# Turning softmax probabilities with VectorE block transposes and SBUF-to-SBUF transfers in place of TensorE transposes

## The edit

The eight TensorE transposes of each step, their uses of the stage banks and the two reads of each are gone. VectorE transposes the 128 x 1024 probabilities in blocks of 32 x 32 into `blocks`; after each second step (a pair) 16 transfers on the sync queue move blocks of 32 partitions, in runs of 64 fp32 numbers, to their partitions in `pt_raw`. The queries are dealt to the tiles in a new order, so that `u` and `r_bias` are read and made by tile. Normalisation goes from VectorE to ScalarE. The high and low part are now split from `pt_raw` (SBUF), one operation of 128 x 1024 each, a step before the value products that use them, and those are a step later than before. The load of the next `x` goes from the sync queue to ScalarE's, and the last four value products come after the last step.

```diff
-MIDDLE = {0: [("u", 2)], 1: [("u", 3), ("v", 0), MEAN], 2: [("v", 1)], 3: [("v", 2), VAR],
-          4: [("v", 3)], 5: [("u", 0)], 6: [("u", 1)], 7: []}
+MIDDLE = {0: [("u", 2)], 1: [("u", 3), MEAN], 2: [("v", 0)], 3: [("v", 1), VAR],
+          4: [("v", 2)], 5: [("u", 0)], 6: [("u", 1)], 7: [("v", 3)]}
...
+    Q32 = 32
+    QUADS = P // Q32
+    MOVES = QUADS * QUADS * 16
+    PAIRS = T // 2
+    UNITS = T
...
-        pt_hi = sb("pt_hi", [P, 2, T, HALF], F32R)
-        pt_lo = sb("pt_lo", [P, 2, T, HALF], F32R)
+        pt_hi = sb("pt_hi", [P, 2, 2, HALF], F32R)
+        pt_lo = sb("pt_lo", [P, 2, 2, HALF], F32R)
...
+        blocks = sb("blocks", [P, 2, T, QUADS, 2 * Q32])
+
+        pt_raw = sb("pt_raw", [P, 2, T, HALF])
...
+        def by_tile(ap):
+            return ap.rearrange("p (i s r) -> p s i r", s=TH, r=Q32)
...
+            def move_pair(b, m):
+
+                h, slot = m // 2, m % 2
+
+                sp.wait_ge(turned, b * T + 2 * m + 2)
+                for i in range(QUADS):
+                    at = slice(i * P + slot * 2 * Q32, i * P + (slot + 1) * 2 * Q32)
+                    for j in range(QUADS):
+                        sp.dma_start(pt_raw[j * Q32:(j + 1) * Q32, h, :, at],
+                                     blocks[i * Q32:(i + 1) * Q32, slot, :, j, :]).then_inc(moved[m], 16)
...
+            def batch(b, first=False):
+                move_pair(b, 0)
                 if not first:
-                    for h in range(2):
-                        store(b - 1, h)
-                        sp.dma_start(resid[:, h], x_dram[b, :, :, h * HALF:(h + 1) * HALF]).then_inc(resid_in[h], 16)
+                    store(b - 1, 0)
+                move_pair(b, 1)
+                if not first:
+                    load_resid(b, 0)
+                move_pair(b, 2)
+                if not first:
+                    store(b - 1, 1)
+                move_pair(b, 3)
+                if not first:
+                    load_resid(b, 1)
...
-            def turn_tile(b, s, part_of):
-
-                pe.wait_ge(probs_ready, b * T + s)
-                for q in range(2):
-                    stage_bank(stage_use(b, ("turn", s, q), part_of))
-                    dst = bank_of(("turn", s, q), part_of)
-                    for j in range(4):
-                        at = (4 * q + j) * P
-                        mm = pe.transpose(dst[:, j * P:(j + 1) * P], probs[:, (s + 1) % 2, at:at + P], ident[:])
-                    mm.then_inc(turned, 1)
-
             def value_product(b, s, part_of):
 
-                quarter, h = (s + 3) % 4, 0 if s in (0, 5, 6, 7) else 1
-                if s == 5:
-
-                    pe.wait_ge(stage_read, stage_use(b, ("v", 3), part_of) + 1)
+                n, quarter = b * UNITS + s - 6, (s - 6) % 4
+                slot = s % 2
+                if s == 6:
+                    pe.wait_ge(stage_read, stage_use(b, ("v", 2), part_of) + 1)
                     if part_of != "first":
-
                         pe.wait_ge(out_ready, b * 4)
...
+                pe.wait_ge(pt_lo_done, n + 1)
+                for j in range(2):
+                    t = 2 * quarter + j
...
+            def turned_high(b, s):
+
+                n, slot = b * UNITS + s - 5, (s - 5) % 2
+                h, quarter = (0 if s in (0, 5, 6, 7) else 1), (s - 5) % 4
+                if quarter == 0:
+                    landed = (b + 1 if s == 5 else b) * MOVES
+                    act.wait_ge(moved[2 * h], landed)
+                    act.wait_ge(moved[2 * h + 1], landed)
+                if not isinstance(n, int) or n >= 2:
+                    act.wait_ge(pv_done, n - 1)
+                act.activation(pt_hi[:, slot], pt_raw[:, h, 2 * quarter:2 * quarter + 2, :], ACT.Copy).then_inc(pt_hi_done, 1)
...
+            def normalise(b, s):
+                act.wait_ge(inv_done, b * T + s + 1)
+                act.activation(probs[:, s % 2, :], probs[:, s % 2, :], ACT.Copy,
+                               scale=row_inv[:, s % 2:s % 2 + 1]).then_inc(normed, 1)
...
+            def turned_low(b, s):
+                n, slot = b * UNITS + s - 5, (s - 5) % 2
+                h, quarter = (0 if s in (0, 5, 6, 7) else 1), (s - 5) % 4
+                dve.wait_ge(pt_hi_done, n + 1)
+                dve.tensor_tensor(pt_lo[:, slot], pt_raw[:, h, 2 * quarter:2 * quarter + 2, :], pt_hi[:, slot].bitcast(F32),
+                                  ALU.subtract).then_inc(pt_lo_done, 1)
+
+            def turn(b, s, first):
+                m, slot = s // 2, (s // 2) % 2
+                if s % 2 == 0 and (not first or m >= 2):
+
+                    dve.wait_ge(moved[(m + 2) % PAIRS], (b + 1 if m >= 2 else b) * MOVES)
+                dve.wait_ge(normed, b * T + s + 1)
+                at = slice((s % 2) * Q32, (s % 2 + 1) * Q32)
+                dve.transpose(blocks[:, slot].rearrange("p t j r -> p (t j) r")[:, :, at],
+                              probs[:, s % 2, :].rearrange("p (j r) -> p j r", r=Q32)).then_inc(turned, 1)
...
                     row_max(b, s)
-                    if not first or s > 0:
-                        turned_low(b, s, part_of)
-                    normalise(b, s)
-                    if not first and s in (0, 4):
+                    if not first or s >= 5:
+                        turned_low(b, s)
+                    invert(b, s)
+                    if not first and s in (1, 5):
                         finish(b - 1, s // 4)
+                    if s == 2 and not last:
+                        centre(b + 1, 0, stage_use(b, MEAN, part_of))
+                    turn(b, s, first)
```

More of the change, by code:

```diff
@@ L87, in attention_block @@
     assert KC == 2 and T == STEPS and HALF == Q and B % 2 == 0
-    assert PER_BATCH % 2 == 0 and all(len(uses) % 2 == 0 for uses in USES.values())
+    assert all(len(uses) % 2 == 0 for uses in USES.values())
     x_dram = x.rearrange("b (k p) w h -> b p k (w h)", p=P)
@@ L176, in attention_block @@
         inv_done = sem("inv_done")
-        probs_ready = sem("probs_ready")
+        normed = sem("normed")
         turned = sem("turned")
+        moved = [sem(f"moved{m}") for m in range(PAIRS)]
         pt_hi_done = sem("pt_hi_done")
+        pt_lo_done = sem("pt_lo_done")
         pv_done = sem("pv_done")
@@ L212, in store, with load_resid @@
                 sp.dma_start(out_dram[b, :, :, h * HALF:(h + 1) * HALF], resid[:, h]).then_inc(stored[h], 16)
[L214 to L221, removed]
-                if not first:
-                    for h in range(2):
-                        store(b - 1, h)
-                        sp.dma_start(resid[:, h], x_dram[b, :, :, h * HALF:(h + 1) * HALF]).then_inc(resid_in[h], 16)
+            def load_resid(b, h):
+                sp.wait_ge(stored[h], b * 16)
+                sp.dma_start(resid[:, h], x_dram[b, :, :, h * HALF:(h + 1) * HALF]).then_inc(resid_in[h], 16)
+            def batch(b, first=False):
+                move_pair(b, 0)
+                if not first:
+                    store(b - 1, 0)
[8 more added lines that the diff above has]
+                    load_resid(b, 1)
             batch(0, first=True)
-            with sp.Fori(0, B // 2 - 1) as pair:
+            with sp.Fori(0, B // 2 - 2) as pair:
                 batch(pair * 2 + 1)
                 batch(pair * 2 + 2)
-            batch(B - 1, last=True)
+            for b in range(B - 3, B):
+                batch(b)
             store(B - 1, 0)
@@ L284, in u_chunk @@
                 dst = bank_of(("u", c), part_of)
-                at = slice(n * HALF, (n + 1) * HALF)
+                half = [by_tile(zz[:, z, k, n * HALF:(n + 1) * HALF]) for zz in (z_hi, z_lo) for k in range(KC)]
                 for k in range(KC):
@@ L290, in u_chunk @@
                     w = slice(m * P, (m + 1) * P)
-                    pe.matmul(dst[:], at_hi[:, k, w], z_hi[:, z, k, at], start=(k == 0), stop=False)
-                    pe.matmul(dst[:], at_hi[:, k, w], z_lo[:, z, k, at], start=False, stop=False)
-                    mm = pe.matmul(dst[:], at_lo[:, k, w], z_hi[:, z, k, at], start=False, stop=(k == KC - 1))
+                    pe.matmul(dst[:], at_hi[:, k, w], half[k], start=(k == 0), stop=False)
+                    pe.matmul(dst[:], at_hi[:, k, w], half[KC + k], start=False, stop=False)
+                    mm = pe.matmul(dst[:], at_lo[:, k, w], half[k], start=False, stop=(k == KC - 1))
                 mm.then_inc(u_mm, 1)
@@ L344, in value_product @@
                 if s == 1:
-                    pe.wait_ge(stage_read, stage_use(b, ("turn", 0, 1), part_of) + 1)
+                    pe.wait_ge(stage_read, stage_use(b - 1, ("v", 3), "last") + 1 if part_of == "tail" else stage_use(b, ("u", 2), part_of))
+                if s == 2:
                     pe.wait_ge(out_ready, b * 4 - 2)
-                for j in range(2 * quarter, 2 * quarter + 2):
+                pe.wait_ge(pt_lo_done, n + 1)
+                for j in range(2):
+                    t = 2 * quarter + j
```

(73 more changed lines are left out.)

43 lines of the change are left out of this document (9 added, 34 removed).

## The program it belongs to

```python
n = w * h                                   # 1024 positions, c = 256 channels
q = jnp.einsum('oc,bcn->bon', Wq, xf) + bq[None, :, None]     # xf = _gn(x), 16 groups
k = jnp.einsum('oc,bcn->bon', Wk, xf) + bk[None, :, None]
v = jnp.einsum('oc,bcn->bon', Wv, xf) + bv[None, :, None]
content_content = jnp.einsum('bci,bcj->bij', q, k)
rel = (rel_h + rel_w).reshape(c, n)
content_position = jnp.einsum('cp,bcj->bpj', rel, q)
attention = jax.nn.softmax(content_content + content_position, axis=-1)
out = jnp.einsum('bcj,bij->bci', v, attention)
x = x + out
```

## Baseline

| what | value |
|---|---|
| time, median of 3 runs | 2042.51 us |
| span of the profiled execution | 2038.8 us |
| TensorE busy (matmul) | 2009.9 us, 99%, x10652 |
| VectorE busy | 1364.5 us, 67% |
| ScalarE busy | 843.0 us, 41% |
| GpSimd busy | 580.6 us, 28% |
| DMA busy, mean of 16 engines | 14.6% (main queue), 50 GB/s |
| window 1000.00 to 1061.40 us | TensorE 61.40, VectorE 41.39, ScalarE 26.18 us busy; granted clock 1.00 |
| issue of one store on the sync queue (L212, at 1002.17 us) | 0.40 us |
| group sums L533 and L537, mean of one | 2276 and 2278 ns |
| output addition L607, mean of one | 742 ns |
| reciprocal L597; `u_sum` L567 and `v_lo` L578, mean of one | 164 ns; 690 and 691 ns |

### Profiler output for the unedited kernel

One profiled execution on the slowest core, in us unless ns is written; L12 is line 12 of the kernel. 1 busy time (PEld: TensorE's weight loads), 2 busy tenths in 40 slices (PEclk: granted clock), 3 DMA queues, 4 the chain that ended last, 5 costly groups with the idle time before them and its releaser, 6 DMA issues.

```text
span 2038.8 us, 29480 instructions
## 1 busy us (share of the span) xinstructions
PE 2009.9 (99%) x10652; PEld 1715.9 (84%) x10652; DVE 1364.5 (67%) x1868; ACT 843.0 (41%) x1411; POOL 580.6 (28%) x291
## 2 busy tenths in 40 slices
PE   6999999999999999999999999999999999999998
PEld 5788888888888888888888888888888888888887
DVE  6667666667667676666676666766666766666654
ACT  3444443444344443434443444434444434444432
POOL 2233223233232332232331323322233313233210
PEclk8999999999999999999999999999999999999999
DMA  2111011111111110111111111101111011111011
GB/s 79 42 42 63 28 55 62 41 61 42 40 62 62 41 62 21 62 62 41 62 40 42 62 54 49 62 21 62 62 41 62 32 51 62 51 51 60 22 41 42
DMA packets 45488, 101.75 MB, mean 50 GB/s; under 512 B 3744, under 2 KB 4512, under 8 KB 45472
## 3 DMA queue, kind: packets, MB, share of 16 engines
q1 hardware_dynamic: 43536, 100.67, 14.6%
q10 hardware_dynamic: 1936, 0.85, 0.2%
HBM read 67.96 MB, written 33.55 MB: 50 GB/s over the span
## 4 chain that ended last, share of the span: by engine, by line
PE 97%; DVE 1%; ACT 0%; DMA 0%; ACTq 0%; POOL 0%; issue 0%; DVEq 0%
PE scores L320 34%; PE sums L352 11%; PE sums L351 11%; PE sums L353 11%; PE stage L332 11%; PE stage L305 3%; PE stage L304 3%; PE stage L303 3%; PE stage L291 3%; PE stage L293 3%; PE stage L292 3%; PE stage L277 0%; DMA rel_sb<-in_L_conv_rel_w 0%; PE sums L363 0%; PE scores L246 0%; PE sums L365 0%
## 5 line engine op out<-in xcount | busy, mean ns | idle before, releaser
L462 ACT ACTIVATE pt_hi<-stage 128x512 fp32r<-128x512 f32 x512 | 278.4, 596 | 587.7 <-PE stage L332 587.7
L592 DVE TENSOR_REDUCE neg_max<-scores 128x1 f32<-128x1024 f32 x256 | 312.8, 1222 | 278.4 <-PE scores L320 278.4
L703 POOL TENSOR_TENSOR u_lo<-u_sum,u_hi 128x512 fp32r<-128x512 f32 x126 | 163.3, 1296 | 940.9 <-ACT u_hi L444 940.9
L351 PE MATMUL sums<-pt_hi,v_hi 128*128 128x512 f32 x1008 | 413.9, 411 | 0.0
L352 PE MATMUL sums<-pt_lo,v_hi 128*128 128x512 f32 x1008 | 393.6, 390 | 0.0
L353 PE MATMUL sums<-pt_hi,v_lo 128*128 128x512 f32 x1008 | 393.1, 390 | 0.0
L586 DVE TENSOR_TENSOR pt_lo<-stage,pt_hi 128x512 fp32r<-128x512 f32 x512 | 327.1, 680 | 0.1
L320 PE MATMUL scores<-z_hi,u_hi 128*128 128x512 f32 x1024 | 322.7, 396 | 0.0
L320 PE MATMUL scores<-z_lo,u_hi 128*128 128x512 f32 x1024 | 317.9, 392 | 0.0
L320 PE MATMUL scores<-z_hi,u_lo 128*128 128x512 f32 x1024 | 317.2, 391 | 0.0
L470 ACT ACTIVATE probs<-scores,neg_max 128x1024 f32<-128x1024 f32 x256 | 286.9, 1121 | 21.7 <-DVE neg_max L592 21.7
(11 more groups left out here) (64 smaller groups left out, 2394.4 us busy)
## 6 DMA issues: line engine op xcount, KB each, us to landing
front<-in_x SPq DMA_DIRECT2D x32, 1024.0 KB, 6.7
resid<-in_x SPq DMA_DIRECT2D x64, 512.0 KB, 3.8
out<-resid SPq DMA_DIRECT2D x63, 512.0 KB, 2.8
out<-resid SPq DMA_DIRECT2D x2, 256.0 KB, 2.1
wq_sb<-in_L_conv_Wq ACTq DMA_DIRECT2D x1, 256.0 KB, 6.1
wk_sb<-in_L_conv_Wk ACTq DMA_DIRECT2D x1, 256.0 KB, 7.8
wv_sb<-in_L_conv_Wv ACTq DMA_DIRECT2D x1, 256.0 KB, 9.6
bq_sb<-in_L_conv_bq ACTq DMA_DIRECT2D x2, 0.5 KB, 8.9
```

The costliest lines, as they stand in the source:

```text
L351: pe.matmul(sums[:, c, :], v_hi[:, j, w], pt_hi[:, h, j, :], start=(j == 0), stop=False)
L462: act.activation(pt_hi[:, t // TH, 4 * q:4 * q + 4, at], bank_of(("turn", s, q), part_of)[:].rearrange("p (j i) -> p j i", j=4), ACT.Copy) ...
L592: dve.tensor_reduce(neg_max[:, s % 2:s % 2 + 1], scores[s % 2][:], AX.X, ALU.max, negate=True).then_inc(max_done, 1)
L703: pool.tensor_tensor(u_lo[:, m, at], u_sum[:, c % 2, :], u_hi[:, m, at].bitcast(F32), ALU.subtract).then_inc(u_ready, 1)
```

## Forecast, written ahead of the run

The prediction took TensorE to bound the kernel, with VectorE a likely co-limit afterwards. A batch falling from 61.4 to about 57.5 us saved 125 us over 32 batches, less 8 at the end: 1925 us, between 1840 and 2070.

## Measured

New time over old: 1.0136, so slower.

The changed kernel takes 2068.95 us (median of four runs, 2068.21 to 2069.42), the one before 2041.76 us beside it: a ratio of 1.0136, 95% interval 1.0121 to 1.015, so it is 27 us slower. The prediction said 1925 us and a range of 1840 to 2070.

The account below looks back on a forecast made before the run.

Parts of the forecast that it names:

- the wait for the transfers, put at 1 us a batch: Before the split of a half: small waits for the moved probabilities, 1 us or so a batch.
- about 10 us of slack: Time before the split of a half needs a pair's transfers, claimed to leave only small waits.
- The mechanism that it named for a slower kernel: Transfers over 15 us a pair, from 60 ns packets or nearly 1 us issues: about 2120 us; chance of slower 0.22.
- The 34 ns for a packet: Price of each 256-byte packet in a pair's transfers: 256 for each engine, 8.7 us, plus 2 us to land.
- A window of 61.40 us: Mid-run window of the profile table, taken as one batch, with TensorE busy for all 61.40 us.
- 8 x 0.87 us: TensorE's transposes removed from a batch's eight steps, 0.87 us a step: 61.4 down to 54.4 us if TensorE stayed full.
- The forecast batch of 57.5 us: Sum for one batch of the changed kernel, against 61.4 before: 125 us saved over 32 batches.
- Co-limit VectorE: VectorE's order of work and waits in each batch, 55 to 57 us, likely to limit beside TensorE.
- its old 1.22 us: Price of VectorE's z_lo in the sum for a batch.
- the round trip: VectorE to ScalarE and back in each step: about 1.1 us of waiting for normalisation, within about 6.1 us.
- The end: After the last step: about 8 us more, the last pair's transfer lying bare before the last four products.

## Afterwards

### Why the prediction was wrong

**The main cause.** The change takes its transposes off TensorE but makes the turned probabilities arrive late. Each pair of tiles is moved by 16 transfers, issued one after the other at 0.65 us each, and lands 12 us after its transpose. ScalarE waits for it in front of the first split of each half batch, 256.7 us in all, with the exponent and VectorE's subtraction, output addition and transpose behind it; TensorE in turn waits for VectorE. With the split reading constant data and waiting for no transfer the kernel took 1932.3 us instead of 2069, so late landing cost 137 us. With the same bytes and packets in 4 wide transfers per pair it took 1943.9 in one run, so nearly all of the 137 comes from issuing a pair as 16 narrow transfers. Without the waits the change would have been 5.2% faster than the kernel before, near the forecast 5.8%; with them the kernel is 1.4% slower.

**The step that failed: the wait for the transfers, put at 1 us a batch.** The prediction priced a pair by its packets, 8.7 us plus 2 us to land, above its 16 issues of 0.40 us (6.4 us), and set that against about 10 us of slack. Measured were 12.0 us for a pair, of which 10.4 are the 16 issues of 0.65 us, and a slack of 9.1 and 7.8 us: ScalarE was ready for the first splits of the two halves that long after the transposes (1013.66 and 1041.81 us, against 1004.61 and 1034.05). The transfer was 1.3 us longer than priced and the slack 1 to 2 us shorter, twice a batch; ScalarE waited 3.0 and 4.3 us in that batch and 256.7 / 32 = 8.0 us a batch over the run. That is worth 3.9 us of a batch's time (62.84 against 58.91 with the waits gone) and 19 us at the end. The prediction's own 10.7 us would not have fitted into that slack either.

The mechanism that it named for a slower kernel, transfers that need more than two steps, isn't what happened: the queue had pauses between pairs (1015.7 to 1021.5 us in one batch). A pair that takes less than two steps still sets the pace, because its latency and the steps of softmax ahead of and behind it form one loop: 12.0 + 17.4 + 12.1 + 21.1 us = 62.6 us, the whole batch.

**Packets: priced too high, and the issues too low.** The 34 ns for a packet rested on a share rounded to 0.2%, which leaves 25 to 43 ns, and on packets of about 440 bytes. With four issues a pair landed after about 6.6 us, issues included, where 34 ns would need 8.7 for the packets alone. An estimate from the page of the changed kernel: the main queue's packets took 41.3% of 16 x 2067.6 us = 13.7 ms; less 3.2 ms for the 68.3 MB of loads and stores, at the rate that such traffic had before the change (14.6% of 16 x 2038.8 us for 100.67 MB), 10.4 ms are left for 524288 packets of 256 bytes, 20 ns each. The Trainium skill, page "DMA: Bandwidth & Descriptors", section "Why small descriptors are slow (HBM only)", says that transfers between SBUF and SBUF don't suffer the penalty of small packets. This trace agrees only in part: the 256-byte packets weren't the limit, but by the same estimate a DMA engine moved 13 bytes per ns in them and 21 in the large packets of the kernel before.

**The base of the sum.** A window of 61.40 us was called one batch. A batch was 62.43 us before the change, from the starts of the same operation 30 batches apart; a window in which an engine is 100% busy says nothing of the period. TensorE's own work after the change is 55.6 us a batch, not 54.4: the prediction took 8 x 0.87 us off a base that was 1.0 us too short. The saving itself was right, 62.43 - 55.6 = 6.9 us a batch. The forecast batch of 57.5 us was 1.4 below the 58.91 of the kernel without the waits, and the base was 1.0 below, so the two errors nearly cancel in the saving (3.9 forecast, 3.5 measured). That the kernel without the waits comes within 8 us of the forecast time is in part luck.

**Co-limit VectorE: right in size, but not what held TensorE up.** Forecast were 55 to 57 us a batch for VectorE's order. In the kernel that waits for no transfer, VectorE's work and its waits for the normalisation come to (1552.0 + 205.6) / 32 = 54.9 us, and a batch takes 58.91. With half of the subtraction left out the kernel gained only 22 us, 0.8 us a batch. The rest is TensorE's: 55.6 us of its own work, 2.9 us of waiting at step 5 for the next batch's `z_lo` (2.4 with the short subtraction) and, as an estimate, 0.4 us for the clock, which fell in eight of 30 batches and cost about 1.6 us each time. The kernel before showed no such wait in its steady part; that its longer steps (7.8 us on average, 62.43 / 8) hid this chain of GpSimd, ScalarE and VectorE is likely but not tested. The sum had no term for it. Its size rests on the traces alone.

**Two stretched operations.** The prediction priced VectorE's `z_lo` at its old 1.22 us and took its centring for mostly hidden. They took 2.97 and 2.01 us on average; in the batch read, GpSimd was working on SBUF data when each began, and each ended 1.1 us after GpSimd's. With the centring put back at the end of step 1 it took 1.23 us and the kernel 2049.8 us, 19 us less. The Trainium skill, page "SBUF — State Buffer", section "SBUF: two separate sides", says that VectorE and GpSimd share a port pair which an operation takes for its whole length, that a VectorE operation with two SBUF inputs takes it against a GpSimd operation that reads SBUF, and that the later one waits. This case agrees: where GpSimd was ahead, VectorE's centring took 3.10 us; where VectorE was ahead by 0.62 us, GpSimd's `u_lo` took 1.76 us instead of 1.30.

**Normalisation on ScalarE: right to have moved.** The prediction counted the round trip, about 1.1 us in which VectorE waits, among the costs. The trace shows it (205.5 us in all), but with the normalisation back on VectorE the kernel took 2098.5 us, 30 us more; without the waits for the landing the same edit cost 48 us (1980.6, one run, against 1932.3). A wait of 1.26 us in 163 of 256 steps was cheaper than 0.96 us of work in every step.

**The end.** Forecast were 8 us more; the stretch behind the last `z_lo` grew by 13.0 us (98.3 to 111.3). ScalarE waited 12.85 us there for the last pair's transfer, and TensorE 12.01 us for the output addition, which stood behind that split on VectorE, in these rows of the changed kernel's timeline:

```profile
2034.47 10.57 SPq L202 DMA_DIRECT2D pt_raw<-blocks  x16
...
2046.61 2.00 ACT L445 ACTIVATE pt_hi<-pt_raw 128x1024 fp32r<-128x1024 f32 x2 [12.85 <-DMA pt_raw<-blocks]
...
2050.30 0.79 PE L346 MATMUL sums<-pt_hi,v_hi 128*128 128x512 f32 x1 [12.01 <-DVE resid L613]
```

For the next 4.0 us the granted clock was 0.50, the lower of TensorE's two levels (1.2 of 2.4 GHz), and the products followed each other at 0.43 us instead of 0.23: nine of them, about 1.8 us more.

**What stays open.** In the changed kernel the clock fell too (0.969 over the run, against 0.997 for the kernel before), and there it cost nothing in a batch: two neighbouring ones at 0.97 and 1.00 took the same time, since the loop of the transfers set the pace. Why it falls in some batches and not in others with the same waits isn't shown. No run separates the number of transfers from their width, and none cut the chain that makes `z_lo`.

### What to carry to other kernels

When data leave an engine and come back by DMA, count the serial issues of the queue first (here 16 x 0.65 us per pair against 4 x 0.83 for the same bytes, and 12.0 us until the pair had landed), then follow the loop from producer through landing to the same producer: a transfer that is shorter than its period can still set the pace. A wait in an engine's fixed order is paid by all that stands behind it, so the first consumer of a transfer should stand as late as the buffers allow; no run tried that here. Take the period of a loop from two starts of one operation that comes once per turn, never from a window of a convenient width.

### What the runs showed of the hardware

- Issues of 64 KB transfers between SBUF and SBUF, back to back, follow each other at 0.65 us on the sync queue, while lone stores and loads of 512 KB took 0.39 to 0.46 us. A 256 KB transfer with four times the packets takes 0.83 us; in the kernel with these transfers the lone 512 KB issues behind the pairs took 0.79 to 1.00 us, and four of the 256 KB issues 6.41 us where they met the load of `x`.
- A 128 x 1024 fp32 block transpose of 32 x 32 blocks on VectorE takes 1.24 us, about the same as a subtraction of the same width from SBUF (1.22 us undisturbed).
- A VectorE subtraction from SBUF of 1.22 us took 3.10 us when a GpSimd operation on SBUF data had begun first, and ended 1.1 us after it; when VectorE began first, GpSimd's operation was the one that took longer (1.76 against 1.30 us).
- A step of TensorE took 8.42 us at a granted clock of 0.81 and 6.86 at 1.00 (the kernel without waits for the landing); where a loop of transfers set the pace, the same fall left the batch at 62.7 us.
